# Layer-norm rows all on ScalarE, the shifts on GpSimd, and the result written one iteration later

**Profile.** The page is one execution under the profiler, slowest core; times in us unless marked ns, Lnnn a source line. Parts: engine busy times, 40 slices in busy tenths (PEclk is TensorE's granted clock), DMA queues, the critical chain, the costliest instruction groups (busy, mean ns, idle before and its releaser), DMA issues.

```text
span 876.7 us, 13234 instructions
## 1 busy us (share of the span) xinstructions
PE 742.1 (85%) x4730; PEld 664.3 (76%) x4730; DVE 754.1 (86%) x1572; ACT 365.0 (42%) x718; POOL 355.5 (41%) x246
## 2 busy tenths in 40 slices
PE   7897889798897988889788896988979888896974
PEld 6786779687686977779677795977869777795863
DVE  6898988989989798898989889798898989888556
ACT  4636334263443526425263433535435263342421
POOL 5362632717345252542717336163442616326001
PEclk9999979999997998989998898999999899899897
DMA  8122020020201102020020201202020020000001
GB/s 260 37 97 96 25 96 1 24 98 24 96 0 58 62 24 96 0 112 7 24 96 24 96 0 33 87 24 96 0 89 31 24 96 25 0 1 24 1 1 48
DMA packets 16728, 44.53 MB, mean 51 GB/s; under 512 B 4544, under 2 KB 5440, under 8 KB 14784
## 3 DMA queue, kind: packets, MB, share of 16 engines
q1 hardware_dynamic: 16704, 44.21, 13.8%
HBM read 35.82 MB, written 8.39 MB: 50 GB/s over the span
## 4 chain that ended last, share of the span: by engine, by line
PE 45%; DVE 37%; issue 11%; POOL 4%; ACT 2%; DMA 1%; DVEq 0%; POOLq 0%; ACTq 0%; SPq 0%
PE bank L490 11%; PE bank L471 10%; DVE shift L817 7%; PE bank L454 5%; PE bank L440 5%; DVE H_bf L769 5%; DVE stats L803 5%; DVE wide L762 4%; DVE y L916 4%; POOL rstd L1099 3%; PE bank L405 3%; PE bank L480 3%; PE bank L431 2%; DVE y L867 2%; PE bank L445 2%
## 5 line engine op out<-in xcount | busy, mean ns | idle before, releaser
L1096 POOL TENSOR_TENSOR varp<-moments,eps_col 128x4 f32<-128x4 f32 x48 | 9.8, 204 | 316.9 <-DVE moments L811 316.9
L1128 POOL TENSOR_TENSOR adj_masked<-adj_raw,maskrow 128x512 f32<-128x512 f32 x64 | 135.6, 2150 | 3.7 <-DMA maskrow<-in_nodemask_dram 3.7
L405 PE MATMUL bank<-wide,HT 128*128 128x256 f32 x512 | 88.2, 348 | 57.8 <-DVE wide L762 57.8
L405 PEld LDWEIGHTS bank<-wide,HT 128*128 128x128 f32 x512 | 85.1, 258 | 64.3 <-DVE wide L762 64.2
L1113 POOL TENSOR_TENSOR gy<-y,gy 128x512 fp32r<-128x512 f32 x30 | 53.1, 1769 | 183.3 <-ACT gy L653 183.3
L649 ACT ACTIVATE z<-z 128x512 f32<-128x512 f32 x64 | 38.4, 624 | 162.8 <-DVE z L937 162.8
L490 PE MATMUL bank<-W2T_hi,wide 128*128 128x256 f32 x512 | 99.5, 286 | 0.5 <-DVE wide L756 0.5
L420 PE MATMUL bank<-W1T_hi,gy 128*128 128x512 f32 x256 | 83.1, 395 | 0.6 <-DVE gy L756 0.6
L490 PEld LDWEIGHTS bank<-W2T_hi,wide 128*128 128x128 f32 x512 | 81.1, 188 | 2.9 <-issue 1.1
L817 DVE SCALAR_TENSOR_TENSOR shift<-moments,rstd 128x4 f32<-128x4 f32 x48 | 59.9, 1248 | 18.8 <-POOL rstd L1099 17.3
L490 PE MATMUL bank<-W2T_lo,wide 128*128 128x256 f32 x256 | 71.9, 281 | 0.0
(11 more groups left out here) (128 smaller groups left out, 1957.4 us busy)
## 6 DMA issues: line engine op xcount, KB each, us to landing
adj_raw<-in_adj_dram SPq DMA_DIRECT2D x15, 1024.0 KB, 4.8
x_raw<-in_x_dram SPq DMA_DIRECT2D x16, 512.0 KB, 5.6
out_dram<-result SPq DMA_DIRECT2D x16, 512.0 KB, 2.6
row<-in_adj_dram SPq DMA_DIRECT2D x16, 256.0 KB, 5.9
maskrow<-in_nodemask_dram SPq DMA_DIRECT2D x16, 256.0 KB, 5.9
adj_raw<-in_adj_dram SPq DMA_DIRECT2D x4, 256.0 KB, 5.7
z<-in_L_gnn_W_dram SPq DMA_DIRECT2D x1, 512.0 KB, 8.7
v<-in_L_gnn_W_dram SPq DMA_DIRECT2D x1, 512.0 KB, 9.7
```

The costliest lines, as they stand in the source:

```text
L405: last = pe.matmul(bank[6 + c // 2][:, cols(c % 2, D)], HT[q][:, e, cols(c)], halves_of(part)[:, e, :], start=(e == 0 and part is m2_hi), ...
L1128: pool.tensor_tensor(adj_masked[q][:, c, :].rearrange("p (k n) -> p k n", k=NB), adj_raw[q][:, c, :].rearrange("p (n k) -> p k n", k=NB), ...
```

**Old kernel.**

| what | before |
|---|---|
| time, median of 3 runs | 879.5 us (879.47 to 884.64) |
| span of the profiled execution | 876.7 us |
| PE busy | 742.1 us, 85% |
| DVE busy | 754.1 us, 86% |
| ACT busy | 365.0 us, 42% |
| POOL busy | 355.5 us, 41% |
| granted PE clock in five stretches of 52 us, from 400 us on | 0.97, 0.90, 0.90, 0.93, 0.97 of full speed |
| chain that ended last | PE 45%, DVE 37%, issue 11%, POOL 4%, ACT 2% |

**Task.**

```python
def layer_norm(x):                       # over the last axis, eps 1e-5
    return (x - mean(x)) * rsqrt(var(x) + 1e-5)

# x [16,512,256], adj [16,512,512] (zero or positive), nodemask [16,512]
def gnn(x):                              # two hypergraph convolutions
    H  = (adj != 0)
    Dn = 1 / (H * adj[:, 0:1, :]).sum(2) # one per node
    Be = 1 / H.sum(1)                    # one per edge
    conv = lambda u, W, b: Dn * (H @ (Be * (H.T @ (u @ W.T)))) + b
    h = relu(conv(x, W1, b1))            # 512 wide
    h = layer_norm(h) * gamma + beta
    return conv(h, W2, b2) + x           # 256 wide

x1 = layer_norm(x + gnn(x))              # layer norm 1 of the kernel
q, k = split(x1 @ Wqk); v = x1 @ Wv
w = mask * (q * (adj @ (k * mask))).sum(-1) / 16
out = layer_norm(x1 + softmax(w, over the 512 nodes) * v)
```

**Patch.** All four blocks of every layer norm are normalised by ACT, the shift is made by POOL from a negated mean, and `finish(i-1)` stands on ACT in step i, behind the high parts of m2. The semaphores of DVE's halves go away.

```diff
             def store(i):
                 sp.wait_ge(result_ready, i)
-                sp.wait_ge(result_end_ready, i)
                 sp.dma_start(out_dram[i - 1], result[:, :, :]).then_inc(stored, 16)
             def last_step():
...
             def transpose_x1(i):
                 pe.wait_ge(x1_ready, i)
-                pe.wait_ge(x1_end_ready, i)
                 for d in range(DB):
                     for c in range(NB):
                         last = pe.transpose(bank[4 + d][:, cols(c)], x1_of(i)[:, c, cols(d)], ident[:, :])
...
                     make_v(i)
                     make_S(i, (0, 1) if scores else (0,))
                 pe.wait_ge(n1_ready, i + 1)
-                pe.wait_ge(n1_end_ready, i + 1)
                 if not tail:
                     pe.wait_ge(W2T_lo_ready, 2)
                 elif prepare:
...
                                               scale=Be[q][:, 2 * h + k:2 * h + k + 1], bias=0.0)
                     last.then_inc(ready, 1)
-            def normalise(n, to, frm, blocks):
-                for k in blocks:
+            def normalise(n, to, frm):
+                for k in range(NB):
                     last = act.activation(to[:, k, :], frm[:, k, :], ACT.Identity,
                                           scale=rstd[n][:, k:k + 1], bias=shift[n][:, k:k + 1])
                 return last
...
             def make_x1(i):
                 act.wait_ge(shift_ready[1], i)
-                normalise(1, x1_of(i), y2_of(i), (0, 1)).then_inc(x1_ready, 1)
+                normalise(1, x1_of(i), y2_of(i)).then_inc(x1_ready, 1)
             def x1T_high(i):
                 for d in range(DB):
...
                 act.wait_ge(shift_ready[2], i)
                 if not (isinstance(i, int) and i < 2):
                     act.wait_ge(stored, 16 * i - 16)
-                normalise(2, result, y2_of(i), (0, 1)).then_inc(result_ready, 1)
+                normalise(2, result, y2_of(i)).then_inc(result_ready, 1)
             def step(i, q, half, prepare, tail, scores):
                 nq = 1 - q
                 if tail:
                     edges_hi(m2_hi, nq, m2_filled, 2, 2 * i - 2, m2_hi_ready)
+                if tail and not (isinstance(i, int) and i < 2):
+                    finish(i - 1)
                 for d in range(DB):
                     rounded(gy_hi[:, d, :], bank[4 + d][:, :], g_filled, 2 * i + d + 1, g_hi_ready)
                 if prepare and tail:
...
                 if tail:
                     make_v(i, 0)
                 act.wait_ge(shift_ready[0], i + 1)
-                normalise(0, z, z, (0, 1)).then_inc(n1_ready, 1)
+                normalise(0, z, z).then_inc(n1_ready, 1)
                 if tail:
                     make_v(i, 1)
                 else:
...
                 if prepare:
                     act.wait_ge(Be_ready, i + 2)
                     edges_hi(m1_hi, nq, m1_filled, 0, 2 * i + 2, m1_hi_ready)
-                if scores:
-                    finish(i)
             def last_step():
                 edges_hi(m2_hi, 1, m2_filled, 2, 2 * B - 2, m2_hi_ready)
...
                 for c in blocks:
                     dve.tensor_scalar(H_bf[:, c, :], adj_raw[q][:, c, :], 0.0, None, ALU.not_equal).then_inc(H_bf_ready, 1)
-            def normalise_end(n, to, frm):
-
-                for k in (2, 3):
-                    last = dve.tensor_scalar(to[:, k, :], frm[:, k, :], rstd[n][:, k:k + 1], shift[n][:, k:k + 1],
-                                             ALU.mult, ALU.add)
-                return last
-
             def guarded_inverse(to, frm, floor, scratch, frm_ready, frm_at, mid_ready, mid_at, ready):
                 dve.wait_ge(frm_ready, frm_at)
...
                 for k in range(4):
                     last = dve.bn_aggr(moments[n][:, k, :], stats[n][:, k, :])
                 last.then_inc(moments_ready[n], 1)
-
-            def take_shift(n, b):
-
-                dve.wait_ge(rstd_ready[n], b + 1)
-                dve.scalar_tensor_tensor(shift[n][:, :], moments[n][:, :, 0], -1.0, rstd[n][:, :],
-                                         ALU.mult, ALU.mult).then_inc(shift_ready[n], 1)
-
             dve.memset(ones[:, :], 1.0).then_inc(ones_ready, 1)
             dve.wait_ge(ident_ready, 1)
...
                 for c in range(2 * h, 2 * h + 2):
                     take_stats(1, y2_of(i), c)
-            def make_x1_end(i):
-                take_shift(1, i - 1)
-                dve.wait_ge(shift_ready[1], i)
-                normalise_end(1, x1_of(i), y2_of(i)).then_inc(x1_end_ready, 1)
-
             def x1T_low(i):
                 for d in range(DB):
                     lo_of(x1T_lo[:, d, :], bank[4 + d][:, :], x1T_hi[:, d, :], x1T_hi_ready, 2 * i - 1 + d, x1T_lo_ready)
...
                 for c in range(NB):
                     dve.wait_ge(y3_ready, NB * i - NB + c + 1)
                     take_stats(2, y2_of(i), c)
-
-            def finish(i):
-
-                take_shift(2, i - 1)
-                dve.wait_ge(shift_ready[2], i)
-                if not (isinstance(i, int) and i < 2):
-                    dve.wait_ge(stored, 16 * i - 16)
-                normalise_end(2, result, y2_of(i)).then_inc(result_end_ready, 1)
             def step(i, q, half, prepare, tail, scores):
                 nq = 1 - q
...
                     dve.wait_ge(rows_loaded, 48)
                 make_z(0)
                 make_z(1)
-                if tail:
-                    make_x1_end(i)
                 relu_stats(i, 0)
                 make_z(2)
                 if not tail:
...
                 else:
                     dve.wait_ge(adj_in[1], 16)
                     make_H_bf(1, range(NB))
-                take_shift(0, i)
-                dve.wait_ge(shift_ready[0], i + 1)
-                normalise_end(0, z, z).then_inc(n1_end_ready, 1)
                 if prepare:
                     dve.wait_ge(row0_in[nq], 16 * (half + q) + 16)
                     sum_degree(nq, (0,))
...
                 if prepare:
                     edges_lo(m1_lo, m1_hi, nq, 0, 1, 2 * i + 4, m1_hi_ready, m1_lo_ready)
                     make_Dn(i + 1, nq)
-                if scores:
-                    finish(i)
             def last_step():
                 dve.wait_ge(masked_ready, NB * B)
...
                 await_stats(1, B - 1)
                 take_moments(1)
                 score(B - 1, 0, 3)
-                make_x1_end(B)
                 make_w(B - 1)
                 x1T_low(B)
                 make_max(B - 1)
...
                 take_moments(2)
                 score(B, 1, 0)
                 score(B, 1, 1)
-                finish(B - 1)
                 score(B, 1, 2)
                 score(B, 1, 3)
                 make_w(B)
...
                 y3_stats(B)
                 await_stats(2, B - 1)
                 take_moments(2)
-                finish(B)
             steps(dve, step, last_step)
...
             def inverse_std(n, b):
                 pool.wait_ge(moments_ready[n], b + 1)
-                pool.tensor_tensor(varp[n][:, :], moments[n][:, :, 1], eps_col[:, :], ALU.add)\
+                pool.tensor_tensor(moments[n][:, :, 0], moments[n][:, :, 0], minus_one[:, :], ALU.mult)\
+                    .then_inc(minus_mean_ready[n], 1)
+                pool.tensor_tensor(moments[n][:, :, 1], moments[n][:, :, 1], eps_col[:, :], ALU.add)\
                     .then_inc(varp_ready[n], 1)
                 pool.wait_ge(varp_ready[n], b + 1)
-                pool.tensor_tensor(rstd[n][:, :], varp[n][:, :], minus_half[:, :], ALU.pow).then_inc(rstd_ready[n], 1)
+                pool.tensor_tensor(rstd[n][:, :], moments[n][:, :, 1], minus_half[:, :], ALU.pow).then_inc(rstd_ready[n], 1)
+                pool.wait_ge(rstd_ready[n], b + 1)
+                pool.wait_ge(minus_mean_ready[n], b + 1)
+                pool.tensor_tensor(shift[n][:, :], moments[n][:, :, 0], rstd[n][:, :], ALU.mult).then_inc(shift_ready[n], 1)
             pool.memset(minus_half[:, :], -0.5).then_inc(half_ready, 1)
+            pool.memset(minus_one[:, :], -1.0).then_inc(half_ready, 1)
             pool.memset(eps_col[:, :], EPS).then_inc(half_ready, 1)
             pool.memset(ident[:, :], 0.0).then_inc(ident_zero, 1)
             pool.wait_ge(ident_zero, 1)
             pool.affine_select(out=ident[:, :], in_=ident[:, :], compare_op=ALU.not_equal, fill=1.0, base=0,
                                pattern=[[-1, P]], channel_multiplier=1).then_inc(ident_ready, 1)
             x_low(0, 0)
-            pool.wait_ge(half_ready, 2)
+            pool.wait_ge(half_ready, 3)
             def y1_low(i, h):
                 pool.wait_ge(y1_hi_ready, 2 * i + h + 1)
```

More of the change, by code:

```diff
@@ L110, in graph_kernel @@
         moments = [sb(f"moments{n}", [P, 4, 2]) for n in range(3)]
-        varp = [sb(f"varp{n}", [P, 4]) for n in range(3)]
         rstd = [sb(f"rstd{n}", [P, 4]) for n in range(3)]
         shift = [sb(f"shift{n}", [P, 4]) for n in range(3)]
+        minus_one = sb("minus_one", [P, 4])
```

(2 more changed lines are left out.)

**Estimate beforehand.** The prediction took the kernel to be bound by TensorE and VectorE in turns. Its terms summed to about 5.3 us in each of 14 or 15 iterations, 75 to 80 us, giving 804 us, between 789 and 830.

**Effect.** Run time went down by 9.5%.

The kernel after takes 796.4 us (median of four runs, 795.25 to 797.3), the kernel before 880.1 us beside it: a ratio of 0.905, with a 95% interval of 0.902 to 0.907. The profiled execution has a span of 795.5 us, where the one before had 876.7. The prediction was 804 us, between 789 and 830.

A forecast was written before the change was run, and what follows sets the result against it.

The forecast's parts named there:

- Step 1: Result in the loop: VectorE's 2.08 us shift and 4.20 us result blocks beside GpSimd's mask product delay m2's low parts.
- Step 2: Before y2: m2's low parts can start near 418.6 instead of 424.6, so TensorE's wait of about 4 us goes.
- 4.1 + 2 - 0.7: Per iteration: y2 wait removed, plus x1 gain, less n1 cost; given as about 5.3 us.
- Step 3: Before x1 transposes: shift and rows take about 2.6 us instead of 4.8; TensorE keeps a 1 to 2 us wait.
- Step 4: Before n1 transposes: four ACT blocks replace two beside VectorE's two, costing 0.5 to 1 us an iteration.
- Step 5: VectorE's H_bf blocks move beside the mask product and take some 2 us each, eating part of m2's gain.
- the case that this undoes the gain: H_bf delays g's low parts and z as much as result blocks did, n1 rows cost 1 us: about 890 us.
- the idle time there: ACT, busy 42%, has 4.68 us idle just where the result was made.

The follow-up runs named there:

- the result part alone: Kernel before with only the last layer norm changed: result rows all on ScalarE behind m2's high parts, shift on GpSimd; 821.8 us, ratio 0.935.
- the x1 and n1 parts alone: Kernel before with only the x1 and n1 layer norms changed: all rows on ScalarE, shifts on GpSimd; 844.8 us, ratio 0.961.

**Why the prediction was right.**

**The main cause.** In each iteration there is a stretch, from TensorE's first g product to its first x1 transpose, that is one chain through VectorE: VectorE is busy 22.44 of its 22.82 us before. The change shortens that stretch from 22.93 to 16.44 us in the mean; the rest of the iteration, in which TensorE is busy throughout before, grows from 30.02 to 30.62 (means of 13 each). Counted from x1 transpose to x1 transpose, which takes in another first and last stretch, the first 13 iterations went from 52.85 us to 47.18 in the mean, which is 74 of the 81 us by which the span fell; the next one gained 9.8 us and the two ends gave 2 back. The two parts of the change add up in VectorE's stretch: the result part alone took 4.20 us out of it (821.8 us in all), the x1 and n1 parts alone 2.29 us (844.8 us), together 6.49, and the whole change 6.49.

**Step 1: VectorE's tiny shift and the result blocks are slow because GpSimd runs beside them, and hold up m2's low parts.** Right, and shown for the shift and the result blocks. With GpSimd's mask product merely held back until VectorE had written the result, nothing else changed, the shift took 0.16 us in place of 2.08 and two result blocks 0.74 in place of 4.20, and the kernel took 849.2 us. The Trainium skill says in SBUF — State Buffer, section "SBUF: two separate sides", that VectorE and GpSimd share one pair of ports, "an **exclusive lock**, not a bandwidth split", held for a whole instruction, against VectorE instructions with two SBUF inputs or in a 2-port mode. The traces agree: before, a result block had a median of 2.17 us, and one mask block of GpSimd a mean of 2.15 us; each VectorE block seems to wait out one GpSimd block. Not every operation with an SBUF input was slowed: m2's low parts, which also read a PSUM bank, took 1.65 us for four in the same place, and all 128 operations of that kind in the kernel before took 0.45 to 0.49 us each, with GpSimd busy or idle. The prediction gave the slow x1 shift and rows (1.85 and 2.85 us) the same source. That fits, but no run isolates it: GpSimd runs there not the mask product but two others over 128x1024 elements (1.89 and 2.35 us), and with the mask product held back they stayed at 1.84 and 2.84 us.

**Step 2: the low parts of m2 come 6.0 us earlier, and TensorE's stall of about 4 us goes.** Right: they are done 1.96 us after the first g product in place of 7.88. The stall of 57.8 us is gone. But the sum (4.1 + 2 - 0.7, which makes 5.4, not 5.3) took the stall itself, 4.1 us, as the gain, and has no term for the slower H_bf blocks, though the text names them. That is the wrong ledger. The right one is the chain: 5.9 us earlier, less 1.7 us by which the four H_bf blocks (adj != 0 in bf16, for the next graph) got slower (4.17 to 5.86 us), net 4.2. The two numbers agree here by chance. That the stall itself was not the price is shown by the kernel before with 34 filler products in the stall: no stall, y2 in 4.04 us in place of 5.34, and VectorE's stretch did not shrink in the mean (22.94 us against 22.93).

**Step 3: the x1 rows gain about 2 us.** Right in size, and wrong in where it would be seen. From the moments of x1 to the transposes it took 6.27 us before (434.92 to 441.19) and 3.96 after (445.64 to 449.60): 2.3 us. The prediction read it as a wait that would fall from 3.5 to between 1 and 2 us; the wait was still 2.6 to 3.0 us. TensorE came earlier to it, since it had lost its stall and its half clock, while the chain had not got shorter by as much.

**Step 4: the n1 rows, all on ScalarE, cost 0.5 to 1 us.** Right, at the upper edge as a wait (about 1.05 us each, 19.7 in all). As time of TensorE's part of the iteration it is 0.5 to 0.6 us where both kernels had full clock (with the x1 and n1 parts alone 29.52 us, with the whole change 29.41, against 28.92 before), and about 1 us where both had 0.94 to 0.95 of it (30.95 us against 29.9).

**Step 5: H_bf beside the mask product takes 2 us a block.** Nearly: 1.6 us each for the two right beside it; the mean of all blocks rose from 1.02 to 1.38 us. The prediction had named 890 us for the case that this undoes the gain; it did not.

**What the sum left out: TensorE's clock.** The mean granted clock rose from 0.924 to 0.966 and TensorE's busy time fell by 33 us, which looks like 40% of the gain. It is not: most of it lay in the y2 products, which ran partly at half clock behind the stall (32 products in 5.34 us, 3.93 after; 88.2 us in all against 62.9), inside the stretch that VectorE's chain sets. In that part of the iteration it was worth next to nothing: with 34 filler products in the stall the y2 products ran at full clock and the stretch took 22.94 us in the mean, against 22.93. Only in 3 of 13 stretches, in which the half clock lasted 6.8 us, did VectorE wait for y2 before, 0.35 to 0.43 us. The Trainium skill gives, in TensorE: Matmul & The Clock Gate, section "Terms", the penalty of a low clock as about the time spent at it times the share of the clock that is missing; an estimate by that rule is 1.7 us for 3.34 us at half, and the y2 products lost about that (5.34 less 3.93 is 1.4). In the rest of the iteration a low clock does cost time of the kernel: three such stretches before, with the same work, took 30.92, 29.74 and 28.92 us at clocks of 0.91, 0.95 and 1.00. The kernel with the x1 and n1 parts alone took 844.8 us, 15 us less than the 860 expected from VectorE's chain and a price of 1.0 us for the n1 rows. Of the 1.5 us by which that part of its iteration was shorter than expected, 1.1 go with the clock, which was 1.00 there in all 13 iterations (28.92 us against 30.02 before, without the n1 rows), and 0.4 with a lower price of the n1 rows. Why its clock stayed up is not shown.

**Why 796 and not 804.** The prediction counted 5.3 us in each of 14 or 15 iterations, 75 to 80 us; it was 5.7 in 13 of them, and the last full one gained 9.8 us (52.9 to 43.1, between x1 transposes). No next graph is prepared there, so that it has no H_bf blocks to be slowed: VectorE's stretch fell from 21.8 to 13.7 us.

**The order on ScalarE was part of it.** With the result written ahead of the high parts of m2, at the end of its own step, and all else as after, the kernel took 833.2 us. ScalarE then waited 3.00 us for the shift, although the first half of the m2 products was done, and VectorE 3.50 us for ScalarE. VectorE had the same work as after (604 us against 608), so its load is not what counts. The prediction named the idle time there, but did not price the place; put back by itself it costs 37 of the 84 us.

**Left open.** How far the clock falls in TensorE's part of the iteration differs from kernel to kernel (mean 0.91 to 1.00), and no run here isolates what decides it. After the change a clock of 0.94 there goes with about 1.5 us more in 10 of 13 iterations (30.95 us, against 29.41 at 1.00). How the gain divides between moving the shifts to GpSimd and moving the rows to ScalarE was not tried.

**What to carry to other kernels.**

Cut an iteration where one engine's list hands over to another's, and ask of each stretch which engine is busy throughout: the gain of a change is what that engine's chain loses, not the stall seen elsewhere. A stall ahead of a stage whose end is set by another chain was worth next to nothing by itself here, even with the half clock behind it; filling it with spare work is a cheap test. Look also for tiny VectorE operations that take 2 us: what runs on GpSimd beside them tells whether to move them or to move GpSimd's work, and once another engine takes them, its list must not hold a late wait in front of early work.

**What the runs showed of the hardware.**

A 128x4 VectorE operation took 2.08 us beside a GpSimd product and 0.16 us without one; the same shift on GpSimd took 0.20 us. The TensorE clock fell to half (0.50, 1.2 GHz) for 3.34 us, from 0.34 us before the end of a stall of 4.11 us, and the 32 products that followed took 5.34 us, where they took 3.93 in the kernel after; with products issued in that stall the clock was 1.00 in it and through the products behind it. At a stall of 2.98 us ahead of the x1 transposes after the change, the clock was still 1.00, and dropped only behind it, with TensorE busy:

```profile
399.40:402.38 2.98, 0.00 (x1) 0.00 (x1) 2.31 (x4) 2.44 (x6) 2.82 (x4) 1.00 0.00 0
402.38:404.10 1.72, 1.72 (x17) 1.71 (x18) 1.09 (x2) 1.49 (x4) 1.72 (x1) 0.84 0.00 0
404.10:407.50 3.40, 3.40 (x11) 2.67 (x11) 2.08 (x4) 2.25 (x7) 0.41 (x1) 0.58 0.44 152
```

These are windows of the kernel after, in the columns used above.
